# Moving GpSimd's norm and sums to the group boundaries, turning the probabilities later, and low parts on VectorE in the last group

## What was changed

GpSimd's program loses the pieces between the steps: the norm for group 3 (`norm_x(3)`) and both bias sums now stand behind the last subtraction of group 0 or 1. TensorE turns the probabilities of a group behind the first four units of the next (in the last group still before the last output), and attends behind the units of step 4; ScalarE and VectorE follow that order. The exponentials go in two halves, a step apart. ScalarE takes x_hi before the outputs of a tree. The lag sums stand at step 0 of a later group. In the last group VectorE makes the low parts straight from the masked units (`finish_masked`), and ScalarE's full relu and GpSimd's subtraction are not made.

```diff
--- before.py
+++ after.py
@@ -41,11 +41,11 @@
 
 FIRST = dict(ninth=0, ninth_off=1, weigh=2, lag_sum=3, turn=3, wspec=5, prod2=(6, 7), agg=9, scale=10, outproj=11,
              residual=12, mean1=13, rstd1=14, norm1=15, xturn=16, split=17, route=17, decide=18, path=19, select=20,
-             x=7, q=9, prod=(10, 11), corr=13, top=16, less8=17, scores=20, smax=21, pturn=23,
+             x=7, q=9, prod=(10, 11), corr=13, top=16, less8=17, scores=20, smax=21,
              ninth2=19, ninth2_off=22, weigh2=23)
-LATER = dict(lag_sum=2, turn=1, wspec=3, prod2=(4, 5), agg=7, scale=8, outproj=9,
+LATER = dict(lag_sum=0, turn=1, wspec=3, prod2=(4, 5), agg=7, scale=8, outproj=9,
              residual=10, mean1=11, rstd1=12, norm1=13, xturn=14, split=15, route=16, decide=17, path=18, select=19,
-             x=5, q=7, prod=(8, 9), corr=11, top=14, less8=15, scores=18, smax=20, pturn=23,
+             x=5, q=7, prod=(8, 9), corr=11, top=14, less8=15, scores=18, smax=20,
              ninth2=18, ninth2_off=21, weigh2=22)
 AHEAD = 4
 BUFFERS = 6
@@ -120,9 +120,14 @@
 MASKED = masked_steps()
 
 
-def plain_steps(g, s):
-
-    return sum(1 for key, n in MASKED.items() if n is None and key <= (g, s))
+def low_on_vector(g, s):
+
+    return MASKED[g, s] is None or g == GROUPS - 1
+
+
+def vector_lows(g, s):
+
+    return sum(1 for key in MASKED if low_on_vector(*key) and key <= (g, s))
 
 
 class Count:
@@ -460,17 +465,16 @@
             norm_x(2)
             for g in range(GROUPS):
                 for s in range(STEPS):
-                    if g == 0:
-                        if s == PAIRS + 1:
-                            add_output_bias(2)
-                        if s == 2 * PAIRS:
-                            norm_x(3)
-                        if s == 2 * PAIRS + 3:
-                            add_output_bias(3)
-                    if MASKED[g, s] is not None:
+                    if not low_on_vector(g, s):
                         subtract_high(g, s)
-                    if g + 1 < GROUPS and s == STEPS - 1:
-                        take_leaves(g + 1)
+                if g + 1 < GROUPS:
+                    take_leaves(g + 1)
+
+                if g == 0:
+                    norm_x(3)
+                    add_output_bias(2)
+                if g == 1:
+                    add_output_bias(3)
 
         @block.tensor
         def _(pe):
@@ -604,7 +608,7 @@
                 if n > 1:
                     ordinal = MASKED[divmod(n - 2, STEPS)]
                     if ordinal is None:
-                        pe.wait_ge(masked_lo_done, plain_steps(*divmod(n - 2, STEPS)))
+                        pe.wait_ge(masked_lo_done, vector_lows(*divmod(n - 2, STEPS)))
                     else:
                         pe.wait_ge(gated_done, ordinal)
                 else:
@@ -641,8 +645,8 @@
                 pe.wait_ge(masked_hi_done, STEPS * g + s + 1)
                 nc.tensor.matmul(dst[:], w2_hi[:, tree, pair], masked_hi[:, buf], start=False, stop=False)
                 nc.tensor.matmul(dst[:], w2_lo[:, tree, pair], masked_hi[:, buf], start=False, stop=False)
-                if MASKED[g, s] is None:
-                    pe.wait_ge(masked_lo_done, plain_steps(g, s))
+                if low_on_vector(g, s):
+                    pe.wait_ge(masked_lo_done, vector_lows(g, s))
                 else:
                     pe.wait_ge(gated_lo_done, MASKED[g, s])
                 last = nc.tensor.matmul(dst[:], w2_hi[:, tree, pair], masked_lo[:, buf], start=False,
@@ -720,7 +724,9 @@
                             project_x(i, q_bank(i))
                         if s == at["corr"]:
                             correlate(i)
-                    if s == at["pturn"]:
+                    if g > 0 and s == 0:
+                        attend(g - 1)
+                    if g + 1 == GROUPS and s == STEPS - 1:
                         turn_probs(g)
                     leaf_outputs(g, s)
                     if s == at["scores"]:
@@ -731,7 +737,7 @@
                     hidden_units(j, AHEAD - 2)
                     turn_v(g)
                     hidden_units(j, AHEAD - 1)
-                    attend(g)
+                    turn_probs(g)
                 else:
                     turn_last_v(0)
                     turn_last_v(1)
@@ -796,13 +802,15 @@
                 act.wait_ge(v_ps, j + 1)
                 copy(v_spec[:, j], by_seq(src)).then_inc(v_done, 1)
 
-            def lag_exps(j):
-                act.wait_ge(top_done, j + 1)
-                nc.scalar.activation(neg_max[:], top8[:, :, 0], ACT.Copy, scale=-1.0).then_inc(neg_max_done, 1)
-                act.wait_ge(neg_max_done, j + 1)
-
-                act.wait_ge(less8_done, j + 1)
-                for b in range(G):
+            def lag_exps(j, batches):
+                for b in batches:
+                    if b == 0:
+                        act.wait_ge(top_done, j + 1)
+                        nc.scalar.activation(neg_max[:], top8[:, :, 0], ACT.Copy,
+                                             scale=-1.0).then_inc(neg_max_done, 1)
+                        act.wait_ge(neg_max_done, j + 1)
+
+                        act.wait_ge(less8_done, j + 1)
                     nc.scalar.activation(lag_exp[:, b], by_seq(corr_bank(j))[:, b], ACT.Exp,
                                          bias=neg_max[:, b:b + 1]).then_inc(lag_exp_done, 1)
 
@@ -826,7 +834,7 @@
 
             def relu_full(g, s):
                 n = MASKED[g, s]
-                if n is not None:
+                if not low_on_vector(g, s):
                     buf = gated[n % GATED_BUFFERS][:]
                     nc.scalar.activation(buf, buf, ACT.Relu).then_inc(gated_relu_done, 1)
 
@@ -841,9 +849,9 @@
                 act.wait_ge(v_turned_ps, g + 1)
                 copy(v_sb, by_seq(mlp_ps[0])).then_inc(v_turned, 1)
 
-            def softmax_exps(g):
+            def softmax_exps(g, batches):
                 act.wait_ge(s_bias_done, g + 1)
-                for b in range(G):
+                for b in batches:
                     nc.scalar.activation(probs[:, b], by_seq(turn[2])[:, b], ACT.Exp, bias=s_bias[:, b:b + 1],
                                          scale=ATT_SCALE, accum_out=s_sum[:, b:b + 1]).then_inc(probs_done, 1)
 
@@ -857,28 +865,34 @@
                 at = FIRST if g == 0 else LATER
                 for s in range(STEPS):
                     if g == 0 and s == 1:
-                        lag_exps(1)
+                        lag_exps(1, range(G))
                     if s + AHEAD < STEPS:
                         relu_hi(g, s + AHEAD)
                     if j is not None and s in (STEPS - AHEAD, STEPS - AHEAD + 1):
                         relu_hi(j, s + AHEAD - STEPS)
-                    if s == PAIRS:
-                        take_output(g, 0)
-                    if s == 2 * PAIRS:
-                        take_output(g, 1)
                     if j is not None:
                         if s == at["turn"]:
                             take_lag_weights(j)
                         if s == at["xturn"]:
                             take_x2(j)
+                    if g > 0 and s == 0:
+                        take_probs(g - 1)
+                    if s == PAIRS:
+                        take_output(g, 0)
+                    if s == 2 * PAIRS:
+                        take_output(g, 1)
                     if i is not None:
                         if s == at["x"]:
                             take_x_spectra(i, turn[2])
                         if s == at["less8"] + 1:
-                            lag_exps(i)
+                            lag_exps(i, (0, 1))
+                        if s == at["less8"] + 2:
+                            lag_exps(i, (2, 3))
                     if s == at["smax"] + 1:
-                        softmax_exps(g)
-                    if s == at["pturn"]:
+                        softmax_exps(g, (0, 1))
+                    if s == at["smax"] + 2:
+                        softmax_exps(g, (2, 3))
+                    if g + 1 == GROUPS and s == STEPS - 1:
                         take_probs(g)
                     if s + AHEAD < STEPS:
                         relu_full(g, s + AHEAD)
@@ -918,7 +932,7 @@
             split_weights(w1_raw, w1_hi, w1_in, w1_hi_done, 0)
             act.wait_ge(table_in, 16)
             copy(path_bf[:], table[:, C_PATH:C_PATH + P]).then_inc(table_cast, 1)
-            lag_exps(0)
+            lag_exps(0, range(G))
             take_k(1, mlp_ps[0])
             take_x_spectra(1, hid_ps[1])
             act.wait_ge(sel_in, 16)
@@ -1105,17 +1119,33 @@
                 dve.wait_ge(hid_ready, STEPS * g + s + 1)
                 dve.wait_ge(b1_in, 16)
                 if n > GATED_BUFFERS:
-                    dve.wait_ge(gated_lo_done, n - GATED_BUFFERS)
+                    if g == GROUPS - 1 and s - GATED_BUFFERS >= HALF_TREE:
+                        dve.wait_ge(masked_lo_done, vector_lows(g, s - GATED_BUFFERS))
+                    else:
```

(19 more changed lines are left out.)

## The computation

```python
x = x + autocorrelation(layernorm(x), ctx)     # 16 x 128 x 128; top 9 of 128 lags by FFT correlation
h = layernorm(x)
q, k, v = fff_q(h), fff_k(h), fff_v(h)         # three trees, depth 4, 16 leaves of 64 hidden units
#   fff: leaf = the path of four hard decisions; relu(h @ w1[leaf] + b1[leaf]) @ w2[leaf] + b2[leaf]
attn = softmax(q @ k.T / sqrt(128))
x = x + attn @ v
```

## The kernel as it stood

| what | value |
|---|---|
| median of 3 runs | 243.22 us (241.84 to 243.66) |
| the profiled execution | 243.31 us, span 241.5 us |
| TensorE products busy | 218.7 us (91%), x1113 |
| VectorE / ScalarE / GpSimd busy | 156.6 / 143.0 / 137.4 us |
| low part on GpSimd, L457 | x76, mean 1290 ns |
| mask on VectorE, L1110 | x76, mean 748 ns |
| high part on ScalarE, masked steps, L825 | x76, mean 630 ns |
| full relu on ScalarE, L831 | x76, mean 618 ns |
| low part on VectorE, unmasked steps, L1121 | x20, mean 689 ns |
| TensorE waits: L684 for ScalarE's exponentials L847 | 4.8 us, 4 times, longest 1.4 |
| TensorE waits: L584 for x_hi | 3.2 us, 3 times, longest 2.2 |
| TensorE waits: L615 for VectorE's mask L1110 | 2.2 us, 3 times, longest 1.4 |

### One profiled run, no edit

How to read it: one execution, slowest core, us unless ns; L and a number is a source line. 1 busy time by engine, 2 the same in 40 slices (tenths; PEclk the granted TensorE clock), 3 DMA queues, 4 the chain that set the end, 5 groups by cost and what they waited for, 6 DMA issues and landing times.

```text
span 241.5 us, 3560 instructions
## 1 busy us (share of the span) xinstructions
PE 218.7 (91%) x1113; PEld 175.8 (73%) x1113; DVE 156.6 (65%) x406; ACT 143.0 (59%) x284; POOL 137.4 (57%) x131
## 2 busy tenths in 40 slices
PE   7779887999999769799999997999979979999983
PEld 6677775787888457587888675878857858888862
DVE  3639777796679554677589878467697626455522
ACT  3326653655825356656644596487447764888861
POOL 4390707587757975017735656066646830989860
PEclk9999999999999959999999999999999999999999
DMA  6998000038300000493110000853300019340001
GB/s 210 312 302 274 0 0 3 16 91 171 87 6 0 0 0 3 104 216 88 52 38 0 0 0 20 182 124 86 90 0 0 0 58 222 106 112 2 3 0 43
DMA packets 19171, 18.24 MB, mean 76 GB/s; under 512 B 1360, under 2 KB 18032, under 8 KB 19152
## 3 DMA queue, kind: packets, MB, share of 16 engines
q1 hardware_dynamic: 18960, 17.83, 29.3%
q10 hardware_dynamic: 192, 0.18, 0.3%
HBM read 16.56 MB, written 1.44 MB: 75 GB/s over the span
## 4 chain that ended last, share of the span: by engine, by line
PE 67%; DVE 15%; ACT 8%; issue 5%; POOL 3%; DVEq 0%; POOLq 0%
PE hid_ps L615 7%; PE hid_ps L616 7%; PE hid_ps L617 7%; PE mlp_ps L642 7%; PE mlp_ps L648 7%; PE mlp_ps L643 6%; DVE gated L1110 3%; ACT masked_hi L825 3%; PE turn_ps L536 2%; ACT w_raw L847 2%; PE turn_ps L537 2%; PE mlp_ps L481 2%; PE turn_ps L508 2%; PE hid_ps L624 2%; PE turn_ps L678 2%
## 5 line engine op out<-in xcount | busy, mean ns | idle before, releaser
L457 POOL TENSOR_TENSOR masked_lo<-gated,masked_hi 128x512 fp32r<-128x512 f32 x76 | 97.0, 1290 | 70.4 <-ACT gated L831 69.4
L825 ACT ACTIVATE masked_hi<-gated 128x512 fp32r<-128x512 f32 x76 | 47.9, 630 | 56.1 <-DVE gated L1110 55.9
L1110 DVE SCALAR_TENSOR_TENSOR gated<-hid_ps,b_col,w_raw 128x512 f32<-128x512 f32 x76 | 56.5, 748 | 33.5 <-PE hid_ps L617 30.0
L831 ACT ACTIVATE gated<-gated 128x512 f32<-128x512 f32 x76 | 47.0, 618 | 0.0
L615 PE MATMUL hid_ps<-x_hi,w_hi 128*128 128x512 f32 x96 | 39.6, 413 | 2.7 <-DVE gated L1110 2.2
L642 PE MATMUL mlp_ps<-masked_hi,w_hi 128*128 128x512 f32 x96 | 41.7, 434 | 0.0
L648 PE MATMUL mlp_ps<-masked_lo,w_hi 128*128 128x512 f32 x96 | 38.6, 402 | 0.8 <-POOL masked_lo L457 0.8
L643 PE MATMUL mlp_ps<-masked_hi,w_lo 128*128 128x512 f32 x96 | 38.3, 399 | 0.0
L616 PE MATMUL hid_ps<-x_lo,w_hi 128*128 128x512 f32 x96 | 38.2, 398 | 0.0
L617 PE MATMUL hid_ps<-x_hi,w_lo 128*128 128x512 f32 x96 | 38.1, 396 | 0.0
L1121 DVE SCALAR_TENSOR_TENSOR masked_lo<-hid_ps,masked_hi 128x512 fp32r<-128x512 f32 x20 | 13.8, 689 | 17.6 <-ACT masked_hi L825 17.3
(11 more groups left out here) (140 smaller groups left out, 323.7 us busy)
## 6 DMA issues: line engine op xcount, KB each, us to landing
w_raw<-leaf_rows_dram SPq DMA_DIRECT2D x38, 256.0 KB, 4.6
w_raw<-w_dram SPq DMA_DIRECT2D x6, 512.0 KB, 7.0
ctx_sb<-ctx_dram SPq DMA_DIRECT2D x4, 256.0 KB, 5.2
out_dram<-x_all SPq DMA_DIRECT2D x3, 256.0 KB, 4.3
x_all<-x_dram SPq DMA_DIRECT2D x2, 256.0 KB, 4.2
x_all<-x_dram SPq DMA_DIRECT2D x1, 512.0 KB, 8.8
sel_raw<-sel_rows_dram SPq DMA_DIRECT2D x1, 432.0 KB, 9.5
leaf_rows_dram<-sel_raw SPq DMA_DIRECT2D x4, 96.0 KB, 1.7
```

The costliest lines, as they stand in the source:

```text
L457: nc.gpsimd.tensor_tensor(masked_lo[:, s % BUFFERS], gated[n % GATED_BUFFERS][:], masked_hi[:, s % BUFFERS].bitcast(F32), ALU.subtract).th ...
L825: nc.scalar.activation(masked_hi[:, s % BUFFERS], source, ACT.Relu).then_inc(masked_hi_done, 1)
L831: nc.scalar.activation(buf, buf, ACT.Relu).then_inc(gated_relu_done, 1)
L1110: nc.vector.scalar_tensor_tensor(gated[n % GATED_BUFFERS][:], hid_ps[s % 2][:], b1_col[:, s:s + 1], masks[load % MASK_BUFFERS][:, (n - 1) ...
```

## Expected

TensorE was taken to pace the middle of every group, so only its standstills count. Terms -5 + 5.6 + 1.3 = +1.9 us, plus a little of a 2.3 us clock cost, gave 245.8 us, range 240.5 to 250.5.

## Measured

The edit cost 5.0% of the run time.

The changed kernel takes 255.64 us (median of 4 runs, 253.2 to 255.82) where the kernel before took 243.31 us in the same comparison: a ratio of 1.050, 95% interval 1.043 to 1.056. It is slower by 12.3 us.

A forecast was written before the change was run, and what follows sets the result against it.

The forecast's parts named there:

- The side: Whole kernel: slower; chances were slower by over 1% 0.47, within 1% 0.36, faster by over 1% 0.17.
- The main cause: Group boundaries: attend waits for mask 0.75, relu 0.63 and copy 0.60 us, since ScalarE's copy follows step 4's relu.
- the clock behind the standstills: Group boundaries: one of the 3.3 us standstills may lower the clock, costing another 2.3 us as in group 0.
- a little of it: Clock at the boundaries: only a little of the possible 2.3 us was taken into the forecast.
- The waits themselves: Attend at the three boundaries: standstills of 3.3 us after groups 0 and 1, about 2.3 us after group 2.
- The copy of v: Group boundaries: some 0.5 us for v, added to attend's waits.
- the net of the boundaries without the clock: Three boundaries: lose about 2.2 + 2.2 + 1.2 = 5.6 us against some 1.6 us of standstill in all before.
- The gain in group 0: Group 0: 5 us back from GpSimd's norm behind the group and x_hi ahead of the output.
- both parts: Group 0: norm behind the group and x_hi ahead of the output, against waits of 0.77 and 2.21 us.
- The end: Kernel end: VectorE makes two low parts before the softmax maximum, moving the exponentials back by about 1.3 us.

## Review

### Why the prediction was wrong

The side was right, the size was not: 245.8 us was forecast with a range up to 250.5 us, and 255.64 us measured. The kernel before took 243.31 us.

**The main cause** was in the forecast: TensorE's attend waits for ScalarE's copy of the turned probabilities, which stands behind the relu of step 4, which waits for VectorE's mask. Moving only that copy ahead of that relu takes the changed kernel from 255.64 to 240.50 us; putting the whole boundary order back (turn, attend, output rows and lag sums where they stood before) gives 243.03 us; the boundary order alone, on the kernel before, costs 13.5 us (256.36 against 242.89 us).

**The step that failed: the clock behind the standstills.** The prediction added up the waits, said that one of the standstills "may also lower the clock" for 2.3 us, and took "a little of it", about 0.7 us. In the changed kernel all three did. Behind them TensorE worked 6.2, 3.8 and 4.3 us at a granted clock of 0.50, 0.55 and 0.60 on average, products starting 0.43 us apart (the 1.2 GHz level) instead of 0.23 us: an estimate of 6.5 us. That it is the standstill was shown by filling it: with twelve products whose result nobody reads in front of attend, attend started at 103.32 us as before (103.27 us), took 1.16 instead of 2.08 us, the granted clock behind all three boundaries was 1.00, and the kernel took 250.91 us; its trace is 5.8 us ahead at the last turn of the probabilities. The kernel before had the warning in it, a standstill of 2.21 us with a low clock behind; waits of 3 us should have been priced with the clock as the likeliest case, though not as a certain one: with the boundary's order alone on the kernel before, the clock stayed up behind a wait of 3.38 us. The Trainium skill, in "TensorE: Matmul & The Clock Gate", Part 1, has the array run at one of two rates by how busy it was of late. The trace agrees, with products 0.43 us apart behind the standstills and 0.23 us elsewhere.

**The waits themselves** were forecast at 3.3, 3.3 and 2.3 us and are 2.99, 3.42 and 3.35 us. The third was taken 1.05 us too low. There are no lag sums in front of the mask behind group 2, but then VectorE waits 1.19 us for the masks to arrive from DRAM, a wait that the late mask of the kernel before had hidden. The copy of v costs TensorE another 0.8 us in three waits, where 0.5 us each was forecast. So the net of the boundaries without the clock, forecast at 5.6 us, came to 6.4 us (9.8 + 0.8 - 4.2). That it is this near is partly luck, as errors of both signs are in it.

**A loss that was overlooked: the lag exponentials in two halves.** All four must be done before the scores. The second half stands behind a relu that waits for VectorE's mask, and TensorE waits 1.17 and 1.30 us for it, against one wait of 0.24 us before; the prediction had no term for it. In one piece those waits fell to one of 0.2 us, but the kernel's time (254.17 us) shows no clear gain, as attend waited 1.1 us longer instead.

**The gain in group 0** was forecast at 5 us. The scores start 2.75 us earlier, 3.9 us without the new wait of 1.17 us. GpSimd's norm and sums moved alone gave 2.1 us (ratio 0.990): TensorE still waited 1.8 us for x_hi and the clock was still 0.88 from 84 to 98 us. With x_hi taken ahead of the output that wait is 1.3 us and the clock 1.00. The forecast named both parts; its size was about 1 us too high, because it took nearly all of the two waits (0.77 and 2.21 us) as gone, and 1.34 us of the wait for x_hi stayed.

**The end** was forecast at 1.3 us and cost 1.2 us: the turn waits 1.77 us for the exponentials, where it waited 0.6 us before. The traces show no other cost of VectorE's low parts in the last group: with the boundary put back the kernel that still has them ties with the kernel before. No run has these low parts alone.

Together: -3.9 us in group 0, +2.2 for the split, +1.2 at the end. TensorE's waits at the boundaries grew from 4.2 us (1.42, 1.38, 1.38) for the turn to 9.8 us for attend, +5.6, and +0.8 for v. The clock behind the boundaries is +6.5 us by the granted clock, or +5.8 us by the filled kernel. That gives 11.7 to 12.4 us, against 12.3 us measured.

### What to carry to other kernels

An engine's program is a queue: before putting a short copy into a later step, look at what the instruction in front of it waits for, for it inherits that whole chain. A single call on ScalarE, one place too late, cost 15 us here, and one place earlier made the same change a gain. And price a standstill of TensorE twice, once as the wait and once as the slower products behind it; here the second (5.8 to 6.5 us) was as large as the first (5.6 us).

### What the runs showed of the hardware

The length of the last standstill alone does not say whether the clock falls. With the new boundary order alone on the kernel before, waits of 2.99, 4.26 and 3.38 us stood ahead of attend; the first two were followed by products 0.43 us apart, the third by products at the full rate. At the kernel's end, the last turn's wait for the exponentials was 1.77 us in the changed kernel and in the one with only ScalarE's copy moved ahead of the relu; in the latter attend at the very end then took twice as long, here from its trace and under it from that of the changed kernel:

```profile
234.52 2.05 PE L673 MATMUL turn_ps<-w_raw 128*128 128x128 f32 x8
```

```profile
249.57 1.13 PE L673 MATMUL turn_ps<-w_raw 128*128 128x128 f32 x8 [0.35 <-ACT w_raw L784]
```

From the last turn to the end that is 8.28 against 7.28 us, so 1.0 us. The same 2.05 us stand in the traces of the kernel with the twelve unread products and of the one with the boundary put back; with the lag exponentials in one piece it was 1.13 us.

The times of one kernel fall into two heaps, and the mean granted clock of each run parts them in the same way. With the copy moved, 239.44 and 239.78 us had a mean clock of 1.00, 241.22 and 241.38 us one of 0.986; in the trace of the last of these the clock is low only at the kernel's end. With the boundary put back, five runs at 0.999 or 1.00 took 241.84 to 242.51 us and five at 0.986 or 0.993 took 243.55 to 244.07 us. The heaps need not come from the same stretch in every kernel: with only GpSimd's work moved, 239.05, 239.26 and 239.29 us had 0.997 to 0.999, and five runs from 240.70 to 241.34 us had 0.992 or 0.993, but in the trace, which is of one of the five, nearly all of the low clock lies from 84 to 98 us and little at the end. Why one run has such a stretch and the next has not is not shown, nor why the heaps are some 1.7 us apart where the stretch at the end accounts for 1.0 us. The page of the Trainium skill named above says in the same part, of a kernel's start, that the number of slow products varies from run to run of the same kernel. No trace here has a low clock at the start (1.00 up to 50 us in all); what varies here is the mean granted clock through stretches later in the kernel.
